# Causal mask of the diagonal score block: added by VectorE in PSUM instead of by a matmul on TensorE

**Trace summary.** The page is one execution under the profiler, slowest core; times in us unless marked ns, Lnnn a source line. Parts: engine busy times, 40 slices in busy tenths (PEclk is TensorE's granted clock), DMA queues, the critical chain, the costliest instruction groups (busy, mean ns, idle before and its releaser), DMA issues. The chain is left out here.

```text
span 3428.5 us, 70486 instructions
## 1 busy us (share of the span) xinstructions
PE 3070.2 (90%) x20864; PEld 2673.4 (78%) x20864; DVE 2377.8 (69%) x5266; ACT 1733.7 (51%) x4075; POOL 1811.4 (53%) x3269
## 2 busy tenths in 40 slices
PE   3389999998999998999999889999998858999997
PEld 1279999887888887888888778888887537777786
DVE  2366666767787877677788767777787616777775
ACT  2255665555555554555555455555554224555553
POOL 0053454435556654465555455565552456777775
PEclk8599999999999999999999999999999878999999
DMA  8411010112111111211111121111114348999997
GB/s 285 169 44 41 28 43 28 64 38 87 47 40 40 58 65 38 76 60 43 58 40 40 65 90 41 41 59 41 40 71 157 86 80 218 244 236 239 239 238 160
DMA packets 186355, 323.63 MB, mean 94 GB/s; under 512 B 27361, under 2 KB 105057, under 8 KB 176849
## 3 DMA queue, kind: packets, MB, share of 16 engines
q1 hardware_dynamic: 130096, 227.18, 19.4%
q0 software_dynamic: 41344, 75.72, 12.0%
q10 hardware_dynamic: 14752, 18.88, 1.6%
HBM read 227.28 MB, written 94.51 MB: 94 GB/s over the span
## 5 line engine op out<-in xcount | busy, mean ns | idle before, releaser
L716 POOL TENSOR_TENSOR attnT<-scaled,attnT 128x256 fp32r<-128x256 f32 x256 | 188.1, 735 | 755.0 <-ACT attnT L809 753.8
L983 DVE TENSOR_TENSOR pT<-bank,pT 128x512 fp32r<-128x512 f32 (+3 forms) x768 | 401.5, 551 | 59.4 <-ACT pT L822 57.0
L822 ACT ACTIVATE pT<-bank 128x512 fp32r<-128x512 f32 (+3 forms) x768 | 352.9, 500 | 169.9 <-PE bank L1294 169.6
L965 DVE TENSOR_REDUCE nmax<-psS 128x1 f32<-128x128 f32 (+7 forms) x512 | 383.8, 750 | 20.9 <-PE psS L1279 13.5
L796 ACT ACTIVATE probs<-psS,nmax 128x128 f32<-128x128 f32 (+7 forms) x512 | 389.0, 760 | 11.5 <-DVE nmax L965 11.4
L97 PE MATMUL bank<-pT,lat 128*128 128x256 f32 (+1 forms) x1280 | 368.7, 288 | 0.0
L98 PE MATMUL bank<-pT,lat 128*128 128x256 f32 (+1 forms) x1280 | 361.8, 283 | 0.0
L99 PE MATMUL bank<-pT,lat 128*128 128x256 f32 (+1 forms) x1280 | 360.7, 282 | 0.0
L97 PE MATMUL bank<-wqk,xnT 128*128 128x256 f32 x1024 | 308.9, 302 | 54.2 <-DVE kT L959 53.2
L1294 PE MATMUL bank<-ident,probs 128*128 128x128 f32 x2304 | 342.1, 276 | 7.4 <-DVE pT L983 7.1
L777 ACT ACTIVATE sq<-bank 128x512 f32<-128x512 f32 x256 | 153.5, 600 | 336.2 <-PE bank L99 333.6
(11 more groups left out here) (355 smaller groups left out, 9688.7 us busy)
## 6 DMA issues: line engine op xcount, KB each, us to landing
wqk<-wqk_split SPq DMA_DIRECT2D x32, 1280.0 KB, 6.1
wvo<-wvo_split SPq DMA_DIRECT2D x32, 1024.0 KB, 4.9
gu_raw<-in_w_gate SPq DMA_DIRECT2D x64, 352.0 KB, 4.7
gu_raw<-in_w_up SPq DMA_DIRECT2D x64, 352.0 KB, 6.4
dn_raw<-in_w_down SPq DMA_DIRECT2D x64, 256.0 KB, 3.7
xT_rows<-xrT SPq DMA_DIRECT2D x24, 512.0 KB, 2.6
xs<-xT_rows SPq DMA_DIRECT2D x6, 2048.0 KB, 10.5
wqk_split<-part ACTq DMA_DIRECT2D x10, 1024.0 KB, 7.8
```

The costliest lines, as they stand in the source:

```text
L716: nc.gpsimd.tensor_tensor(attnT[:, 1, h, at], scaled[u % 4][:], attnT[:, 0, h, at].bitcast(F32), ALU.subtract).then_inc(S["attn_low"], 1)
L822: nc.scalar.activation(pT[u % 2][:, 0, 4 * c:4 * c + k, (n % 2) * P:(n % 2 + 1) * P], psT[c][:, 0:k * P].rearrange("p (j q) -> p j q", q=P ...
L965: nc.vector.tensor_reduce(nmax[:, n % 4:n % 4 + 1], psS[:, n % 2, 0:(t + 1) * P], AX.X, ALU.max, negate=True).then_inc(S["max_made"], 1)
L983: nc.vector.tensor_tensor(pT[u % 2][:, 1][at], psT[c][:, 0:k * P].rearrange("p (j q) -> p j q", q=P), pT[u % 2][:, 0][at].bitcast(F32), AL ...
```

**Starting point.**

| what | before |
|---|---|
| median of 3 runs | 3421.13 us (3420.03 to 3421.87) |
| profiled execution | 3430.28 us, span 3428.5 us |
| TensorE matmul busy | 3070.2 us (90%) |
| VectorE busy | 2377.8 us (69%) |
| ScalarE busy | 1733.7 us (51%) |
| GpSimd busy | 1811.4 us (53%) |
| row maximum, L965, 512 times | 383.8 us busy, 750 ns each |
| score tiles | mask matmuls from 183.3 to 2595.0 us |
| 1480 to 2110 us: TensorE waits for kT from VectorE (L959) | 19.5 us in 16 waits, longest 1.5 us |

**Computes.**

```python
scores = jnp.einsum('bhqd,bhkd->bhqk', q, k) * scale
causal = jnp.tril(jnp.ones((s, s), bool))
scores = jnp.where(causal[None, None], scores, jnp.finfo(scores.dtype).min)
attn = jax.nn.softmax(scores, axis=-1)
out = jnp.einsum('bhqk,bhkd->bhqd', attn, v)
...
x = x + _L0_attn_ref(_layernorm(x, axis=-1), ...)
x = x + _L0_ffn_ref(_layernorm(x, axis=-1), ...)
```

**Change tried.** The mask matmul goes, and the last product of the scores closes the accumulation. Before the row maximum, VectorE adds the same bf16 mask to the diagonal block of the scores in PSUM, in place, and the maximum waits for that add through a new semaphore.

```diff
         def row_max(G, n):
             t = n % TILES
             dve.wait_ge(S["scored"], STEPS * G + n + 1)
+            own = psS[:, n % 2, t * P:(t + 1) * P]
+            nc.vector.tensor_tensor(own, own, causal[:], ALU.add).then_inc(S["scores_masked"], 1)
+            dve.wait_ge(S["scores_masked"], STEPS * G + n + 1)
             nc.vector.tensor_reduce(nmax[:, n % 4:n % 4 + 1], psS[:, n % 2, 0:(t + 1) * P], AX.X, ALU.max,
                                     negate=True).then_inc(S["max_made"], 1)
...
             for first in range(0, t + 1, 4):
                 at = slice(first * P, min(first + 4, t + 1) * P)
-                diagonal = first + 4 > t
-                last = mm3(psS[:, n % 2, at], q, parts(kT[:, h], at), True, not diagonal)
-                if diagonal:
-                    last = nc.tensor.matmul(psS[:, n % 2, t * P:(t + 1) * P], ident_b[:], causal[:], start=False, stop=True)
+                last = mm3(psS[:, n % 2, at], q, parts(kT[:, h], at), True, True)
             last.then_inc(S["scored"], 1)
```

More of the change, by code:

```diff
@@ L461, in pipeline @@
         "ms_made", "ms_halved", "seeded", "newton_chain", "rn_made", "qk_normed", "qk_turned", "qkT_high", "qkT_low",
-        "scored", "max_made", "exped", "rinv_made", "p_turned", "pT_high", "pT_low",
+        "scored", "scores_masked", "max_made", "exped", "rinv_made", "p_turned", "pT_high", "pT_low",
         "valued", "rinv_spread", "attn_scaled", "attn_high", "attn_low", "rows_made", "rows_added",
```

**Forecast.** The prediction took TensorE to set the pace mostly, with VectorE ending last in a third of the routing tiles. Gains of 14 and 28 us against a 55 us loss gave net +13 us: 3434 us, range 3385 to 3485.

**Effect.** New time over old: 1.0032, so close to no change.

The changed kernel takes 3430.53 us (median of 19 runs, 3424.76 to 3441.14); the kernel before takes 3420.03 us beside it (19 runs, 3415.78 to 3428.51). The ratio is 1.0032, 95% interval 1.0023 to 1.0041: 10.5 us slower. The profiled execution of the changed kernel has a span of 3423.0 us, less than that of before (3428.5 us). The attention lasts longer in it, 181.7 to 2600.3 us from the first to the last start of a score product against 182.6 to 2594.3 us, which is 6.9 us more; the experts behind it took less. Their code is the same in all eight kernels of this document, and they took between 822.7 us (the changed kernel) and 837.5 us in the single traces. So the profiled executions are compared here by their attention stretch only, and a few microseconds between two of them can still be chance.

What follows compares the result with a forecast made beforehand.

Steps and rivals of the forecast that it cites:

- What the mask matmul costs TensorE: In each of 512 score tiles, the small mask matmul costs TensorE about 0.11 us, 56 us if everything were TensorE-bound.
- What the add costs VectorE: Per score tile, a 128x128 PSUM add of 0.28 us plus the maximum's 0.15 us wait for it: 0.43 us.
- The first batch, without routing, keeps its saving: In the first batch, 128 tiles gain 0.11 us each, 14 us.
- a third of the tiles lose the whole 0.43 us: In three routing batches, VectorE ends last in 127 of 384 tiles, losing 55 us; the other 257 gain 28 us.
- The rival: In attention, TensorE runs two tiles ahead, VectorE's gaps absorb its lag: about 3375 us; chance 0.36 of over 0.2% faster.

**Why the prediction came out right, and what its steps were worth.**

The main cause: the 512 adds occupy VectorE's queue for 0.33 us each, and at a few fixed places of each group TensorE waits for something that VectorE hands over, or gets it without slack; there the add turns into idle time of TensorE. With the add put on top of the unchanged kernel it took 45 us more (ratio 1.0131, interval 1.0094 to 1.0168), and with the matmul removed and nothing in its place it took 30 us less (0.9911, 0.9877 to 0.9945). The change is these two together, and it measured 10.5 us more (1.0032, 1.0023 to 1.0041): the add took back all that TensorE had saved, and some more. In a steady group of 16 tiles (the mean of groups 1 to 6 of the second batch, counted from 0) the two nearly cancel, to +0.1 us. In the traces, one of each kernel, the net loss stands in the last group of each batch, 10.4 us together, where the saving hardly arrives, and in single groups in which TensorE's clock fell. The prediction had 13 us more. Its terms, one by one:

- **What the mask matmul costs TensorE: 0.11 us a tile, 56 us in all.** Right for the tile that it was read from: there the step from the last score product to the second product behind it fell from 0.41 to 0.30 us. That tile is among the dearest. At the places of a group where nothing else changed, the matmul's absence saved 0.07 to 0.13 us (0.09 on the mean, with one place that saved nothing), and without any mask the kernel gained 30 us, 0.06 us a tile. The term was nearly twice too large, because one pair of neighbours was priced and because a part of the gain ended in waits: at the first tile of a group TensorE came earlier to a bank that VectorE had not yet emptied, and lost 0.26 us.
- **What the add costs VectorE: 0.28 us and a wait of 0.15 us.** The add took 0.29 us, and the maximum started 0.32 to 0.33 us after it; the extra wait is 0.03 to 0.04 us, not 0.15. The 0.15 us had been taken from a wait between two small routing operations. The Trainium skill, "VectorE: DVE Perf Modes", section "The DRAIN you can't avoid", says that a semaphore after each of a chain of operations costs nothing extra over one after the last; the 0.03 to 0.04 us here are near that, and what the pair would take without the semaphore no run shows.
- **The first batch, without routing, keeps its saving of 14 us.** This failed. By the starts of the score products in the traces, its 128 tiles went from 559.0 to 555.9 us, 3.1 us less; with no mask at all they took 549.1 us. So the matmul's absence was worth 9.9 us there, not 14, and the add, which the prediction put at nothing, took back 6.8 us of it, although VectorE had been busy for only 424.19 of 620 us in the stretch that is mostly this batch. With the matmul still there the add cost this batch 1.6 us.
- **In the three batches with routing a third of the tiles lose the whole 0.43 us, 55 us.** The count was near, the price was too high. In the steady group, with the matmul still there, the add costs nothing in ten of the sixteen tiles, and 0.08 to 0.45 us at each of the other six, 0.24 us on the mean. The 512 adds put 512 x 0.33 = 169 us into VectorE's queue, and 45 us of them reached the end.
- **The rival, that VectorE's gaps absorb the add (3375 us).** They absorb about three quarters of it. That was not enough, since TensorE's saving was only 30 us.

So the net was close in part by luck, because two errors met: TensorE's saving (42 us net of the tiles counted as lost, measured 30) and the price of the add (55 us, measured 45) were both too high.

Two narrower explanations do not carry the result. It is not only the group boundary: with the add in the six tiles around it alone the kernel took 9 us more (1.0026, 1.0013 to 1.0039), with the add in the other ten 6 us less (0.9983, 0.9942 to 1.0024), while a cost that lay wholly at the boundary would have given 18 us or more in either direction. The first interval rules that out, the second just reaches it; in the steady group half of the add's cost (0.70 of 1.43 us) stands at three tiles away from the boundary. And another order of VectorE's work does not heal it: with the add and the maximum moved behind the operations that free the banks, the change still gave no gain (1.0076 with it, 1.0062 without it), and the wait moved from the scaled values to the probabilities and kT. But the maximum then came late itself (ScalarE waited for it for 62.2 us without the change and 124.1 us with it, against 11.4 and 18.4 us in the old order), so that test does not part the add's place from its time. That the time which the add takes from the engine is what counts, since several deliveries behind it are due at once, fits these runs but is argued, not shown.

A third way can be left aside: that the mask makes the tile's own chain of maximum and exponential late for TensorE. By the profile TensorE waited for exponentials for 3.3 us of the attention stretch before and 3.0 us after.

A part of the loss goes by way of TensorE's clock, and how much is open. In the attention stretch the clock records show 99.0 us at the lower level (1.2 GHz) after the change and 69.0 us before; at half speed 30 us more cost at most 15 us directly, by estimate. It is not one trace alone: the mean granted clock is 0.949 to 0.956 in the 19 executions of the changed kernel and 0.955 to 0.964 in 19 of the kernel before. One such fall in the changed kernel, in three neighbouring stretches (PE, PEld, DVE, ACT, POOL busy; granted clock; DMA):

```profile
1646.00:1649.40 3.40, 1.69 (x15) 1.54 (x14) 3.40 (x12) 0.92 (x4) 2.07 (x5) 1.00 0.01 0
1649.40:1652.80 3.40, 3.40 (x18) 3.40 (x18) 2.17 (x8) 0.27 (x1) 0.00 (x0) 0.50 0.00 0
1652.80:1656.00 3.20, 3.20 (x28) 3.20 (x27) 2.69 (x8) 2.62 (x8) 0.56 (x1) 1.00 0.00 0
```

TensorE idled for half of the first stretch (it waited 1.72 us for kT from VectorE, which was busy throughout), and in the second it ran at 0.50 and did 18 products where the third has 28. Ten steady groups (2 to 6 of the second and third batches, counted from 0) show what such falls decide. The kernel before has none in them and the changed one four, of 3.4 us each: the four groups took 0.7 to 2.6 us more than before, the six others 0.3 to 0.7 us less. So in this trace the changed kernel lengthens one of these ten groups only where the clock fell.

The add costs time without any fall, however: on top of the matmul it made each of these ten groups 1.5 to 1.6 us longer, with no fall in them. And the kernel with the add around the boundary alone had 64.8 us at the lower level, less than before, and was slower all the same. The lower clock adds to the cost of the waits and is not needed for it; how much of the 10.5 us is its own no run separates.

**What to carry to other kernels.**

Before work is moved from the engine that sets the pace to one with 20 or 30% of free time, list what that second engine hands back to the first, and how much slack each hand-over has: in the trace, the end of the delivering operation against the start of the operation that uses it, compared with a place where the user is known to wait. Here one scaling ended 0.14 us ahead of its use and the profile showed no wait, but where TensorE did wait for it the distance was 0.15 us: there was no slack. The engine was held for some 0.20 us already, hidden behind the recorded length of the mask matmul, and the change turned that into 0.88 us of idle time. Price a removed instruction at several of its neighbours, not at one, and test both halves alone: removal without replacement, and the replacement on top.

**What the hardware showed that was not expected.**

The bf16 mask matmul of 128 columns cost between 0.07 and 0.13 us at nearly all undisturbed places, depending on what stands around it. Between fp32 products of 384 and 256 columns its presence put off the second product behind it by 0.11 us, while only 0.04 us lie between its own start (1504.11 us in the trace of the kernel before) and the start of the next product (1504.15). And a wait can hide behind such a matmul: where the next product was held, it started 0.24 us after the mask matmul, and since that is recorded with 0.23 us, the profile shows no idle time.
